# All eight row pieces ahead of the attention in the second step, and three reordered operations, in a two-step graph layer

### What is the reference?

```python
h = relu(layernorm(x))
R = (adj + I) / rowsum(adj + I)
Xf = Xa = h; Z = 0
for n in range(2):
    logits = (Xa @ W1.T @ W2.T) @ (Xa @ W3.T).T       # 4096 x 4096
    p = softmax(logits)
    A = p, on the largest entries of a row whose mass reaches 0.9; renormalised
    Xf = R @ Xf
    Xa = A @ Xa
    Z += Xf @ U1[n].T + Xa @ U2[n].T
out = x + layernorm(h + Z) * ln_g + ln_b
```

### What does the change do?

In the second step, `places` now puts 2 + 6 pieces of each row ahead of the attention and none behind it (before: 3 + 3 ahead, 2 behind), and TensorE does the first two of them ahead of the logits. ScalarE does `sign_sum` of LAST ahead of the copy `xa_t`, and `relu_sum` of MID ahead of the copy `xT`. VectorE takes a finished row of the second step out of PSUM after the second half of the candidates instead of after the first. The ring and the order of SyncE's queue stay.

```diff
@@ places, n == 1
             if b == 0:
-                return (0, 4, 2, 0)
-            if b < NT - 4:
-                return (3, 3, 2, 0)
-            if b == NT - 4:
-                return (3, 3, 0, 0)
+                return (0, 4, 0, 0)
+            if b < NT - 3:
+                return (2, 6, 0, 0)
             return (0, 0, 0, 0)
@@ TensorE
+                if n == 1:
+                    adjacency(j, a[0])
                 if tile(b + 2):
                     logits(n, b + 2, 2)
                     logits(n, b + 2, 3)
-                adjacency(j, a[0])
+                if n == 0:
+                    adjacency(j, a[0])
                 adjacency(j + a[0], a[1])
@@ ScalarE
                 if tile(b):
                     relu_sum(n, b, LAST)
+                if tile(b + 1):
+                    powers(n, b + 1, FIRST)
+                if tile(b):
+                    sign_sum(n, b, LAST)
                 if n == 0 and tile(b - 2):
                     act.wait_ge(attn_read, 2 * (G - 1))
                     act.wait_ge(al_ready, G - 1)
                     nc.scalar.activation(xa_t[:], psA[:, 0:D], ACT.Copy, scale=al[(G - 2) % 4]).then_inc(mixed_ready, 1)
                 if tile(b + 1):
-                    powers(n, b + 1, FIRST)
-                if tile(b):
-                    sign_sum(n, b, LAST)
+                    relu_sum(n, b + 1, MID)
                 if n == 0 and has_event(b - 1):
...
                     nc.scalar.copy(xT[:, lo:hi, :].rearrange("p k n -> p (k n)"),
                                    psP_all[:, lo * P:hi * P]).then_inc(xt_ready, 1)
-                if tile(b + 1):
-                    relu_sum(n, b + 1, MID)
                 if tile(b):
                     powers(n, b, LAST)
@@ VectorE
-                if r is not None:
+                if r is not None and r < NT:
                     v.wait_ge(adj_used, NPC * (r + 1))
-                    if r < NT:
-                        V.reciprocal(rs[:, r:r + 1], psR[:, D:W]).then_inc(scales_ready, 1)
-                    else:
-                        f = zf[:, (r - NT) % ZR, :]
-                        v.wait_ge(z_in[(r - NT) % ZR], 16 * ((r - NT) // ZR + 1))
-                        V.scalar_tensor_tensor(f, psR[:, 0:D], rs[:, r - NT:r - NT + 1], f, ALU.mult, ALU.add).then_inc(f_done, 1)
+                    V.reciprocal(rs[:, r:r + 1], psR[:, D:W]).then_inc(scales_ready, 1)
...
                     segments(SEGS // 2, SEGS)
+                if r is not None and r >= NT:
+                    f = zf[:, (r - NT) % ZR, :]
+                    v.wait_ge(adj_used, NPC * (r + 1))
+                    v.wait_ge(z_in[(r - NT) % ZR], 16 * ((r - NT) // ZR + 1))
+                    V.scalar_tensor_tensor(f, psR[:, 0:D], rs[:, r - NT:r - NT + 1], f, ALU.mult, ALU.add).then_inc(f_done, 1)
+                if tile(b):
                     fence()
                     rounds()
```

### What did one profiled run look like?

How to read it: one execution, slowest core, us unless ns; L and a number is a source line. 1 busy time by engine, 2 the same in 40 slices (tenths; PEclk the granted TensorE clock), 3 DMA queues, 4 the chain that set the end, 5 groups by cost and what they waited for, 6 DMA issues and landing times.

```text
span 2774.4 us, 37561 instructions
## 1 busy us (share of the span) xinstructions
PE 2366.2 (85%) x10308; PEld 1996.3 (72%) x10308; DVE 2138.5 (77%) x5462; ACT 1846.7 (67%) x1331; POOL 1056.8 (38%) x2952
## 2 busy tenths in 40 slices
PE   6679999999999999999888799879769999999644
PEld 3557877877788778778666577768657777777534
DVE  5287777778777778877742888888888888888884
ACT  3678667767866767777506777757747777777640
POOL 0133322222332232333201465545635556555452
PEclk9789999999999999999989799999989999999877
DMA  4247667766765766675675476757556677777444
GB/s 154 69 120 183 155 157 188 190 161 155 193 153 155 193 173 159 168 182 157 160 196 181 124 189 187 190 157 188 150 151 183 188 189 189 190 198 194 116 104 114
DMA packets 692720, 458.06 MB, mean 165 GB/s; under 512 B 554656, under 2 KB 609504, under 8 KB 676000
## 3 DMA queue, kind: packets, MB, share of 16 engines
q1 hardware_dynamic: 692384, 454.64, 62.3%
HBM read 297.24 MB, written 157.29 MB: 164 GB/s over the span
## 4 chain that ended last, share of the span: by engine, by line
issue 42%; PE 18%; POOLq 12%; DVE 11%; SPq 6%; DMA 4%; DVEq 4%; POOL 4%
POOLq L451 12%; PE psA L618 9%; PE psR L599 7%; SPq L353 4%; DMA AT<-t_s 3%; DVEq L803 3%; DVE cand L903 2%; DVE E L980 2%; DVE M L896 1%; DVE M L1097 1%; SPq L364 1%; PE psL L578 1%; PE psL L579 1%; POOL thr L485 1%; DVE order L913 1%
## 5 line engine op out<-in xcount | busy, mean ns | idle before, releaser
L618 PE MATMUL psA<-XA,AT 128*128 128x256 f32 x4096 | 986.9, 402 | 229.4 <-DMA AT<-t_s 229.4
L618 PEld LDWEIGHTS psA<-XA,AT 128*128 128x128 f32 x4096 | 848.4, 208 | 359.8 <-DMA AT<-t_s 251.0
L719 ACT ACTIVATE sink<-E,thr 128x4096 uint8<-128x4096 f32 x192 | 712.2, 3709 | 225.5 <-DVE thr L881 130.0
L726 ACT ACTIVATE sink<-E,thr 128x4096 uint8<-128x4096 f32 x192 | 712.2, 3709 | 15.1 <-issue 0.4
L599 PE MATMUL psR<-XA,adj 128*128 128x257 f32 x2048 | 462.2, 382 | 8.0 <-DMA adj<-adj_dram 8.0
L599 PE MATMUL psR<-XB,adj 128*128 128x256 f32 x2048 | 455.9, 381 | 1.7 <-DMA adj<-adj_dram 1.7
L599 PEld LDWEIGHTS psR<-XA,adj 128*128 128x128 f32 x2048 | 389.3, 191 | 72.0 <-DMA adj<-adj_dram 13.2
L599 PEld LDWEIGHTS psR<-XB,adj 128*128 128x128 f32 x2048 | 391.8, 191 | 57.4 <-DMA adj<-adj_dram 2.1
L896 DVE SCALAR_TENSOR_TENSOR M<-E,thr 128x2048 f32<-128x2048 f32 x130 | 305.3, 2349 | 140.2 <-POOL thr L489 131.4
L1104 DVE TENSOR_SCALAR_CACHE_REDUCE E<-psL 128x1024 f32<-128x1024 f32 x256 | 308.8, 1219 | 130.7 <-PE psL L579 119.0
L903 DVE MAX8 cand<-M 128x8 f32<-128x256 f32 x1040 | 352.2, 411 | 6.2 <-issue 1.5
(11 more groups left out here) (159 smaller groups left out, 2234.6 us busy)
## 6 DMA issues: line engine op xcount, KB each, us to landing
adj<-adj_dram SPq DMA_DIRECT2D x512, 256.0 KB, 8.6
t_s<-M SPq DMA_DIRECT2D x512, 256.0 KB, 4.1
AT<-t_s SPq DMA_DIRECT2D x512, 256.0 KB, 6.8
qt<-q_s SPq DMA_DIRECT2D x64, 128.0 KB, 9.7
XB<-x_dram SPq DMA_DIRECT2D x4, 1024.0 KB, 9.6
z_s<-z_t SPq DMA_DIRECT2D x32, 128.0 KB, 7.9
q_s<-kq_t SPq DMA_DIRECT2D x32, 128.0 KB, 7.5
v_s<-v_t SPq DMA_DIRECT2D x32, 128.0 KB, 7.3
```

The source lines that it names most:

```text
L618: last = nc.tensor.matmul(psA[:, 0:D], lhs[:, h, j // 2, j % 2], XA[:, jt, 0:D], start=(jt == 0), stop=(jt == NT - 1))
L719: nc.scalar.activation(sink[:], E[G % 3][:], ACT.Relu, bias=thr[p], scale=-1.0, accum_out=rsum[p])
L726: nc.scalar.activation(sink[:], E[G % 3][:], ACT.Sign, bias=thr[p], scale=-1.0, accum_out=ssum[p]).then_inc(sums_ready[role], 1)
```

### How long did it take before?

| what | value |
|---|---|
| median of 3 runs (lowest to highest) | 2778.76 us (2774.45 to 2782.91) |
| profiled execution, its span | 2776.26 us, 2774.4 us |
| granted TensorE clock, mean | 0.931 of full speed |
| busy: TensorE, VectorE, ScalarE, GpSimd | 85%, 77%, 67%, 38% |
| read and written in DRAM | 297.24 MB, 157.29 MB |
| TensorE attention (L618), idle before it for AT | 986.9 us busy, 229.4 us idle |
| TensorE adj product (L599, both steps), idle before it | 918.1 us busy, 9.7 us idle |

### What was expected?

The prediction took a loop over two bodies to pace the first step, and late pieces delaying the attention to lengthen the second: 2779 - 55 + 195 = about 2920 us, 8 times in 10 between 2835 and 3000.

### Did it help?

New time over old: 1.0756, so slower.

The changed kernel is slower: 2990.64 us (median of 4 runs, 2982.74 to 2994.08) against 2779.91 us, a ratio of 1.0756 with a 95% interval of 1.0728 to 1.0785. The profiled execution spans 2991.4 us.

What follows compares the result with a forecast made beforehand.

Steps and rivals of the forecast that it cites:

- the second step: Second of the kernel's two steps: pieces seven and eight land late, delaying the attention; 7 us a body lost, about 195 us.
- the first step: First of the kernel's two steps: sums ahead of ScalarE's copies bring the threshold earlier; 1.8 us a body, about 55 us gained.
- the second step's loop: Path from a tile's transposes through AT and the attention to z_t: little slack, next z_t due some 35 us later.
- The rival that fell: Second step: late pieces land with AT's first half, leaving the 55 us gain; near 2700 us, chance of faster 0.09.

### Why was the prediction right about the time, and wrong about the first step?

**The main cause: two loads of each row were issued behind the loads of AT.** The kernel became 211 us slower because, with eight pieces of a row of `adj` in front of the attention and a ring of six buffers, SyncE's queue issued pieces seven and eight only after both halves of the transposed tile AT, and the attention had to wait for them. TensorE idled 277.9 us for pieces of the second step (1.7 us before). With these two loads issued ahead of AT's, and all else as changed, the kernel took 2741.7 us instead of 2990.64; with two loads put behind AT's in the kernel before, and all else as before, it took 3148.73 in its one run instead of 2779.6. The first shows that the late loads were necessary for the loss, the second that they suffice for one.

**The second step: right in mechanism, and near in size.** The prediction put the loss at 7 us a body, 195 us in all, from the ring, the order of the queue and a landing time of 8.6 us. From the first to the last z_t of the second step it took 210.8 us more than before, 7.5 us for each of the 28 bodies with eight pieces ahead. In one body read from the timeline the seventh piece came 8.75 us after its issue, and the attention started 18.9 us after AT's first load instead of 8.3: 10.6 us later, where 7 to 8 were estimated. Part of the difference is TensorE's clock: after 10.46 us of idling the granted clock was 0.63 over the last two pieces, a mean that lies between the levels 1.2 and 2.4 GHz, and they took 5.82 us where the first two, at 1.00, took 3.62. The attention's first half behind them ran at 1.00 and took 7.09 us, where before, after 3.26 us of idling, it had taken 8.88 at 0.81. These 1.8 us come off the 10.6, and from one z_t to the next the body took 44.6 us instead of 35.8, 8.8 more. The estimate had neither the slower pieces nor the faster attention; that 7 came so near the mean of 7.5 is in part luck. The windows of the two kernels (length, busy us of TensorE, its weight loads, VectorE, ScalarE and GpSimd, granted clock, DMA share, GB/s):

```profile
2229.20:2235.00 5.80, 5.78 (x17) 4.80 (x18) 0.00 (x0) 5.15 (x4) 4.00 (x14) 0.63 0.54 198
2234.90:2242.00 7.10, 7.10 (x34) 6.41 (x33) 5.70 (x29) 6.94 (x6) 2.44 (x10) 1.00 0.38 116
```

```profile
2156.60:2165.50 8.90, 8.90 (x33) 7.66 (x34) 7.71 (x37) 8.75 (x5) 6.44 (x18) 0.81 1.01 307
```

The Trainium skill, "TensorE: Matmul & The Clock Gate", section "Part 1: The HAM clock gate", says that the clock is throttled by default and that activity releases it. The trace agrees: 0.63 just after the wait, 1.00 in the attention behind it.

**Where the loop closed: at z_t, as forecast.** The prediction closed the second step's loop from a tile's transposes through AT and the attention to z_t, by which VectorE takes the finished tile out of PSUM. The chain of work that ended last, followed back through the profile of the changed kernel, shows that loop (start, us, what; smaller links left out):

```profile
2206.17 0.48 DVE z_t L1121
...
2209.47 2.23 DVE M L1098
...
2213.78 4.94 DMA t_s<-M
...
2220.47 8.71 DMA adj<-adj_dram
...
2229.22 5.82 PE psR L597 x16
2235.03 6.93 PE psA L616 x32
...
2243.82 6.94 PE psA L616 x32
2250.79 0.48 DVE z_t L1121
```

The late pieces stand in it behind the store of M, because the loads of AT's second half, which wait for that store, are issued ahead of them. Most of VectorE's new idle time came at another point, where it takes the finished row out of PSUM: 245.6 us against 70.0 before, while the wait at z_t went from 38.1 to 56.8. The larger wait is not in the chain: after it VectorE still reached z_t 1.27 us before the attention had ended.

**The first step: this term failed.** The prediction gave ScalarE's new order 1.8 us a body, 55 us in all, because the sums no longer stood behind the copy xa_t. ScalarE's order alone measured 2774.16 us against 2779.6, about 5 us, and in the changed kernel the first z_t of the second step came no earlier (1592.1 against 1586.0). The mechanism worked: VectorE's idle time for the last threshold fell from 131.4 to 24.9 us over the whole run. But VectorE waits for TensorE at a second point of the same body, the projections (products of a finished tile with the weights, which it takes out for the next step), and the two were tied: between 300 and 1300 us the wait at the threshold was 88.9 us and that at the projections' copy 10.5 before, and 3.2 and 96.7 after. Moving the projections behind the second half of VectorE's candidates without touching ScalarE's order gave 2778.11 us against 2780.38, nothing; doing both gave 2693.37 against 2779.6, with the gain of 81 us in the first step, more than the 55 forecast for ScalarE's order alone. A short wait of 10.5 us looked like no limit only because VectorE had already been held up ahead of it.

**The sum.** 195 us lost and 55 gained were to make 2920; 211 lost and nothing gained made 2991. The range of 2835 to 3000 held the time, near its upper end, and the missing first-step gain is 55 of the 71 us between the forecast's middle and the result; the other 16 are the second step's.

**The rival that fell.** The strongest way to a faster kernel was that the late pieces would land beside AT's first half. They did not: in the body read, piece seven came 8.75 us after its own issue, and the attention then found AT already loaded. That rival's second step, a microsecond or so a body faster, came once the two loads were issued early: that kernel took 2741.7 us, and from the first to the last z_t 1151.2 us where the kernel before took 1176.7. VectorE's wait for the row was 0.8 us there instead of 70.0; that its later place in VectorE's order is what gave these 25 us was not tried by itself.

### What carries over to other kernels?

When more consecutive pieces are consumed than the ring has buffers, look up where in the issuing queue the loads beyond the ring stand: if they stand behind the loads of the next stage, that stage now waits for loads that were issued behind its own. Here this cost 211 us while the mean DMA share fell. Before a gain is booked for taking one wait away, read the next wait on the same engine for the same producer, even a short one: it may be hidden by the first, and then only the two together pay. When a reordering loses, its loads can be moved separately from its arithmetic, which here turned a kernel 7.6% slower into one 1.4% faster.

### What did the hardware show that was not expected?

The mean share of busy DMA engines did not tell how long a load takes to land. From 1650 to 2600 us this share fell from 0.67 to 0.55 with the change, and the pieces still took a median of 8.8 us from 1600 to 2500 us, before and after. The mean hides what is under way when a load is issued: after, the share was 0.87 from 2216 to 2235 us, while AT's loads and the late pieces were in flight, and 0.01 from 2242 to 2250. The loads of zf, which before stood right behind six pieces, and after behind two that SyncE could issue only once TensorE had used pieces seven and eight, fell from 9.1 to 2.8 us. The issues of before (count, KB each, median us to landing), and of after:

```profile
adj<-adj_dram SPq DMA_DIRECT2D x190, 256.0 KB, 8.8
...
zf<-z_s SPq DMA_DIRECT2D x24, 128.0 KB, 9.1
```

```profile
adj<-adj_dram SPq DMA_DIRECT2D x159, 256.0 KB, 8.8
...
zf<-z_s SPq DMA_DIRECT2D x19, 128.0 KB, 2.8
```

The Trainium skill, "DMA: Bandwidth & Descriptors", section "Queues, rings and completion order", says that each DMA engine consumes the descriptors of a ring in order, and that SyncE has one such ring on each engine. These numbers fit that, with 8.75 us for the piece behind AT; but no run here issued the pieces on a second queue, so the place in the queue and the load of the DMA engines at that moment are not separated.
